# An expert feed-forward layer on one core: block 0's first product split into high and low parts, and the rounds of four engines laid in another order

### What is the reference?

```python
h = gelu(einsum('bsh,bhi->bsi', x, Wi[expert_idx]) + bi[expert_idx][:, None, :])     # 256 -> 1024
o = einsum('bsi,bih->bsh', h, Wo[expert_idx]) + bo[expert_idx][:, None, :]           # 1024 -> 256
r = o + x
mu = mean(r, -1);  var = mean(square(r - mu), -1)
y = (r - mu) * rsqrt(var + 1e-12) * gamma[expert_idx] + beta[expert_idx]
```

### What was edited?

Block 0's first product now uses the three fp32r matmuls for banks 1 to 3; bank 0 and the second product of block 0 stay in plain fp32. So ScalarE makes high parts, and VectorE low parts, of block 0's x and of its weights but for the first two chunks, ahead of the first Gelu; all counts of these parts shift by one block. The reloads of the first ring slots of weights and x wait for those parts and bank 0, where they waited for all four banks. In the rounds ScalarE does `x_high` ahead of the first Gelu and `deviations` of the older tile after the first `wo_high`; VectorE does `x_low` ahead of the first `h_low`, `centre(t-1, 0)` ahead of `finish(t-2, 1)` and of bank 1's `h_low`, and `finish(t-1, 0)` ahead of the last `wi_low`; GpSimd adds the residual of block t-1 in round t, where it added that of block t, and fetches x one block ahead instead of two. The last round has the same order without the parts of a next block; before, it had an order of its own.

```diff
         def wi_count(t, piece):
-            return 2 * (t - 1) + piece + 1
+            return 2 * t + piece + 1
+        def wi_piece(t, piece):
+            a, b = wi_half(piece)
+            return (2, b) if t == 0 and piece == 0 else (a, b)
...
         def load_wi(eng, t, e):
             if t == WI_RING:
-                eng.wait_ge(preact_ready, BANKS)
-            elif t > WI_RING:
+                eng.wait_ge(preact_ready, 1)
+            if t >= WI_RING:
                 eng.wait_ge(wi_lo_done, wi_count(t - WI_RING, 1))
...
# GpSimd, a round
-                if t == 0:
+                if t == 1:
                     pool.wait_ge(wo_lo_done[1], 1)
                     residual(0, 0)
                     residual(0, 1)
-                elif t == 1:
-                    pool.wait_ge(centred_done, 2)
-                    residual(1, 0)
-                    residual(1, 1)
                     root(0, 0)
                 else:
+                    if ahead:
+                        pool.wait_ge(x_ready, t + 2)
+                    residual(t - 1, 0)
                     root(t - 2, 1)
-                    pool.wait_ge(wo_lo_done[0], t)
-                    residual(t, 0)
                     root(t - 1, 0)
-                    pool.wait_ge(wo_lo_done[1], t)
-                    residual(t, 1)
+                    if ahead:
+                        pool.wait_ge(wo_lo_done[1], t)
+                    residual(t - 1, 1)
                 if ahead:
-                    load_x(pool, t + 2)
+                    load_x(pool, t + 1)
...
# ScalarE, a round (the last round's own order is gone)
-                wi_high(t + 1, 0)
+                if has_next:
+                    wi_high(t + 1, 0)
+                    x_high(t + 1)
                 gelu(t, 0)
                 h_high(t, 0)
+                wo_high(t, 0)
                 if t >= 3:
                     deviations(t - 2, 1)
-                x_high(t + 1)
-                wo_high(t, 0)
                 gelu(t, 1)
                 h_high(t, 1)
                 wo_high(t, 1)
                 deviations(t - 1, 0)
                 gelu(t, 2)
                 h_high(t, 2)
-                wi_high(t + 1, 1)
+                if has_next:
+                    wi_high(t + 1, 1)
                 gelu(t, 3)
                 h_high(t, 3)
...
+            wi_high(0, 0)
+            x_high(0)
+            wi_high(0, 1)
+            act.wait_ge(table_ready, 1)
+            n = entry(act, T_BLOCKS, MAX_BLOCKS, E)
             for q in range(BANKS):
                 gelu(0, q)
...
# VectorE, the last round before
-                if not has_next:
-
-                    centre(t - 2, 1)
-                    h_low(t, 0)
-                    wo_low(t, 0)
-                    finish(t - 2, 1)
-                    h_low(t, 1)
-                    wo_low(t, 1)
-                    centre(t - 1, 0)
-                    h_low(t, 2)
-                    finish(t - 1, 0)
-                    h_low(t, 3)
-                    return
# VectorE, a round
                     centre(t - 2, 1)
-                wi_low(t + 1, 0)
+                if has_next:
+                    wi_low(t + 1, 0)
+                    x_low(t + 1)
+                h_low(t, 0)
                 if t == 2:
                     finish(0, 0)
-                h_low(t, 0)
-                x_low(t + 1)
+                wo_low(t, 0)
+                centre(t - 1, 0)
                 finish(t - 2, 1)
-                centre(t - 1, 0)
-                wo_low(t, 0)
                 h_low(t, 1)
                 wo_low(t, 1)
                 h_low(t, 2)
-                wi_low(t + 1, 1)
+                finish(t - 1, 0)
+                if has_next:
+                    wi_low(t + 1, 1)
                 h_low(t, 3)
-                finish(t - 1, 0)
...
-            wi_low(1, 0)
-            x_low(1)
-            wi_low(1, 1)
+            for t in range(2):
+                wi_low(t, 0)
+                x_low(t)
+                wi_low(t, 1)
...
# TensorE
             def first_product(t, q):
+                raw = t == 0 and q == 0
...
-                        if t == 0:
+                        if raw:
                             last = nc.tensor.matmul(columns.rearrange("p (j s) -> p j s", j=QUAD), wi_in[:, 0, c, k, :],
```

More of the change, by code:

```diff
@@ L170, in expert_ffn, with wi_half @@
         block = ctx.enter_context(nc.Block())
-        def wi_piece(piece):
+        def wi_half(piece):
             return piece * IC // 2, (piece + 1) * IC // 2
+        def wi_piece(t, piece):
+            a, b = wi_half(piece)
+            return (2, b) if t == 0 and piece == 0 else (a, b)
         def wi_count(t, piece):
-            return 2 * (t - 1) + piece + 1
+            return 2 * t + piece + 1
         def flat(tile, i, chunks):
@@ L241, in load_xT @@
             if t == XT_RING:
-                eng.wait_ge(preact_ready, BANKS)
-            elif t > XT_RING:
-                eng.wait_ge(x_ready, t - XT_RING)
+                eng.wait_ge(preact_ready, 1)
+            if t >= XT_RING:
+                eng.wait_ge(x_ready, t - XT_RING + 1)
             rows = samples(eng, t)
@@ L413, in iteration @@
                     residual(0, 1)
-                elif t == 1:
-                    pool.wait_ge(centred_done, 2)
-                    residual(1, 0)
-                    residual(1, 1)
                     root(0, 0)
                 else:
+                    if ahead:
+                        pool.wait_ge(x_ready, t + 2)
+                    residual(t - 1, 0)
                     root(t - 2, 1)
-                    pool.wait_ge(wo_lo_done[0], t)
-                    residual(t, 0)
                     root(t - 1, 0)
-                    pool.wait_ge(wo_lo_done[1], t)
-                    residual(t, 1)
+                    if ahead:
+                        pool.wait_ge(wo_lo_done[1], t)
+                    residual(t - 1, 1)
                 if ahead:
-                    load_x(pool, t + 2)
+                    load_x(pool, t + 1)
             def end(t):
-                iteration(t - 2, False)
                 iteration(t - 1, False)
+                residual(t - 1, 0)
                 root(t - 2, 1)
+                residual(t - 1, 1)
                 root(t - 1, 0)
@@ L444, in _ @@
             load_x(pool, 1)
-            for t in range(MIN_BLOCKS - 2):
+            for t in range(1, MIN_BLOCKS - 1):
                 iteration(t, True)
-            from_block(pool, n, MIN_BLOCKS, lambda t, _: iteration(t - 2, True), end)
+            from_block(pool, n, MIN_BLOCKS, lambda t, _: iteration(t - 1, True), end)
         @block.scalar
@@ L454, in load_first_wi @@
                 for i in range(2):
-                    a, z = wi_piece(i)
+                    a, z = wi_half(i)
                     act.dma_start(flat(wi_in, t, (a, z)), wi[t, :, i * half:(i + 1) * half],
@@ L469, in _ @@
             load_first_wi(1)
-            act.wait_ge(table_ready, 1)
-            n = entry(act, T_BLOCKS, MAX_BLOCKS, E)
             def wi_high(t, piece):
-                if t == 1:
+                if t < 2:
                     act.wait_ge(first_wi_loaded[t][piece], 16)
@@ L478, in wi_high @@
                     act.wait_ge(wi_loaded[t % WI_RING], loads_of(t, WI_RING) - (16 if t % WI_RING < 2 else 0))
-                if t >= 3:
+                if t >= 2:
                     act.wait_ge(preact_ready, BANKS * (t - 2) + BANKS)
-                nc.scalar.activation(flat(wi_hi, t % 2, wi_piece(piece)), flat(wi_in, t % WI_RING, wi_piece(piece)),
+                nc.scalar.activation(flat(wi_hi, t % 2, wi_piece(t, piece)), flat(wi_in, t % WI_RING, wi_piece(t, piece)),
                                      ACT.Copy).then_inc(wi_hi_done, 1)
@@ L550, in iteration @@
                     return
-                if not has_next:
-                    gelu(t, 0)
-                    h_high(t, 0)
-                    wo_high(t, 0)
[L556 to L564, removed]
-                    return
-                wi_high(t + 1, 0)
+                if has_next:
+                    wi_high(t + 1, 0)
+                    x_high(t + 1)
                 gelu(t, 0)
                 h_high(t, 0)
+                wo_high(t, 0)
                 if t >= 3:
                     deviations(t - 2, 1)
-                x_high(t + 1)
-                wo_high(t, 0)
                 gelu(t, 1)
@@ L654, in wi_low @@
                 dve.wait_ge(wi_hi_done, wi_count(t, piece))
-                nc.vector.tensor_tensor(flat(wi_lo, t % 2, wi_piece(piece)), flat(wi_in, t % WI_RING, wi_piece(piece)),
-                                        flat(wi_hi, t % 2, wi_piece(piece)).bitcast(FP32), ALU.subtract).then_inc(wi_lo_done, 1)
+                nc.vector.tensor_tensor(flat(wi_lo, t % 2, wi_piece(t, piece)), flat(wi_in, t % WI_RING, wi_piece(t, piece)),
+                                        flat(wi_hi, t % 2, wi_piece(t, piece)).bitcast(FP32), ALU.subtract).then_inc(wi_lo_done, 1)
```

(18 more changed lines are left out.)

### What does the profiler show before the change?

How to read it: one execution, slowest core, us unless ns; L and a number is a source line. 1 busy time by engine, 2 the same in 40 slices (tenths; PEclk the granted TensorE clock), 3 DMA queues, 4 the chain that set the end, 5 groups by cost and what they waited for, 6 DMA issues and landing times.

```text
span 124.2 us, 2707 instructions
## 1 busy us (share of the span) xinstructions
PE 114.4 (92%) x866; PEld 110.7 (89%) x866; DVE 92.4 (74%) x185; ACT 91.4 (74%) x180; POOL 65.7 (53%) x84
## 2 busy tenths in 40 slices
PE   5989999999999989999999999999999999983910
PEld 5878888999999989999999999999999999983900
DVE  3410009989664999799799979997997997698670
ACT  2102479898994998898989889988989875965300
POOL 5033007108984598288819854982798092504420
PEclk9999999999999999999999999999999999999998
DMA  2899999999999914996699589949974200010222
GB/s 73 283 276 300 381 390 407 379 403 380 389 392 383 385 62 111 339 374 235 205 368 387 171 241 384 359 109 314 386 267 113 66 3 26 24 42 0 53 71 66
DMA packets 21399, 29.81 MB, mean 240 GB/s; under 512 B 2368, under 2 KB 11584, under 8 KB 21376
## 3 DMA queue, kind: packets, MB, share of 16 engines
q1 hardware_dynamic: 18464, 23.84, 55.9%
q10 hardware_dynamic: 2048, 3.35, 8.1%
q0 software_dynamic: 864, 2.36, 5.4%
HBM read 27.19 MB, written 2.36 MB: 238 GB/s over the span
## 4 chain that ended last, share of the span: by engine, by line
POOL 43%; DVE 15%; issue 14%; DMA 9%; PE 9%; ACT 4%; SPq 3%; POOLq 0%; DVEq 0%; ACTq 0%
POOL xs L260 15%; POOL xs L394 12%; POOL var_eps L401 8%; POOL rstd L404 7%; PE preact L822 7%; DMA params<-vectors 7%; DVE wo_r L661 6%; DVE r L680 3%; DVE centred L686 2%; DMA xT_in<-x_columns 2%; PE preact L778 2%; SPq L248 2%; DVE xs L710 2%; ACT preact L512 2%; DVE less_mean L683 1%
## 5 line engine op out<-in xcount | busy, mean ns | idle before, releaser
L858 PE MATMUL sums_ps<-wo_r,h_lo 128*128 128x256 f32 x128 | 36.7, 287 | 2.6 <-DVE h_lo L673 2.6
L825 PE MATMUL preact<-xT_r,wi_lo 128*128 128x256 f32 x128 | 36.3, 283 | 0.0
L798 PE MATMUL sums_ps<-wo_r,h_hi 128*128 128x256 f32 x128 | 36.0, 282 | 0.0
L798 PE MATMUL preact<-xT_r,wi_hi 128*128 128x256 f32 x128 | 36.0, 282 | 0.0
L799 PE MATMUL preact<-xT_r,wi_hi 128*128 128x256 f32 x128 | 36.0, 281 | 0.0
L799 PE MATMUL sums_ps<-wo_r,h_hi 128*128 128x256 f32 x128 | 36.0, 281 | 0.0
L260 POOL DMA_INDIRECT xs<-x_rows,row_of x18 | 23.8, 1324 | 18.0 <-DMA wi_in<-w_in 8.5
L394 POOL TENSOR_TENSOR xs<-xs,params 128x256 f32<-128x256 f32 x18 | 18.8, 1050 | 23.0 <-DVE wo_r L661 17.3
L655 DVE TENSOR_TENSOR wi_lo<-wi_in,wi_hi 128x1024 fp32r<-128x1024 f32 x16 | 19.4, 1215 | 11.3 <-ACT wi_hi L481 11.3
L858 PEld LDWEIGHTS sums_ps<-wo_r,h_lo 128*128 128x128 f32 x128 | 24.1, 188 | 3.2 <-DVE h_lo L673 3.2
L825 PEld LDWEIGHTS preact<-xT_r,wi_lo 128*128 128x128 f32 x128 | 24.1, 188 | 0.0
(11 more groups left out here) (70 smaller groups left out, 121.4 us busy)
## 6 DMA issues: line engine op xcount, KB each, us to landing
wo_in<-w_out SPq DMA_DIRECT2D x8, 1024.0 KB, 8.4
wi_in<-w_in SPq DMA_DIRECT2D x7, 1024.0 KB, 6.2
params<-vectors SPq DMA_DIRECT2D x9, 388.0 KB, 6.1
y_rows<-xs SPq DMA_DIRECT2D x35, 64.0 KB, 2.1
xT_in<-x_columns SPq DMA_DIRECT2D x34, 64.0 KB, 4.7
wi_in<-w_in ACTq DMA_DIRECT2D x4, 512.0 KB, 5.8
wo_in<-w_out ACTq DMA_DIRECT2D x2, 512.0 KB, 4.6
xs<-x_rows,row_of POOLq DMA_INDIRECT x18, 6.3
```

What stands on the lines that cost most here:

```text
L798: nc.tensor.matmul(columns, weight, parts[:, 0, :], start=False, stop=False)
L825: nc.tensor.matmul(columns, wi_lo[:, t % 2, c, k, :], xT_r[:, t % 2, k, 0, :], start=(k == 0), stop=False)
L858: nc.tensor.matmul(columns, h_lo[:, t % 2, c, tokens], wo_r[:, t % 2, c, 0, :], start=(c == 0), stop=False)
```

### How fast was the old version?

| | |
|---|---|
| time, median of 3 runs | 126.82 us (126.74 to 126.83) |
| the profiled execution | 125.98 us, span 124.2 us |
| TensorE matmuls (PE) | busy 114.4 us, 92% |
| VectorE (DVE) | busy 92.4 us, 74% |
| ScalarE (ACT) | busy 91.4 us, 74% |
| GpSimd (POOL) | busy 65.7 us, 53% |
| data moved | 29.81 MB, mean 240 GB/s |

### Faster or slower?

New time over old: 0.9623, so faster.

The changed kernel took 122.09 us (median; 121.6 to 123.72) against 126.78 us: ratio 0.9623, 95% interval 0.9585 to 0.9661. In a second comparison, on another occasion, it took 122.26 us against 126.62 us: ratio 0.9666, interval 0.9620 to 0.9711. So by the medians it is 4.4 to 4.7 us faster.

What follows compares the result with a forecast made beforehand. The prediction took TensorE to bound the rounds, though not near the end. Split banks (0.9 us) and the last round's waits and smaller gaps (2.4 + 0.4) summed to 3.7 us, hence 123.1 us, range 121.6 to 125.0 us.

Steps and rivals of the forecast that it cites:

- TensorE bounds the rounds, and an earlier `h_low` can't show in the middle: Middle rounds: TensorE is busy 11.00 of 11.00 us, so `h_low` ending earlier brings no gain there.
- VectorE has 0.9 us to spare per round, so `h_low` comes earlier: Rounds: VectorE has 10.06 us of work in 11.00, so a block's `h_low` should end earlier against TensorE.
- Three split banks save 0.9 us directly on TensorE's path: Block 0's first product: a split bank takes 1.42 us, a plain one 1.73, so three save 0.9 us.
- The high and low parts cost some 5 us, and the low parts are ready before bank 0 is done: Block 0's start: some 5 us of copies and subtractions, fitted in while VectorE idles and ScalarE mostly waits for banks.
- The last product loses its waits, worth 2.4 + 0.4 us: Last round: `h_low` no longer queues behind late centring; most of 2.6 us of waits go, with some 0.5 us of gaps.
- The way to the other side, VectorE stalled by an early centring and a late root: Seven rounds: `h_low` delayed 0.7 us in each, 4.9 us lost against 3.7 gained, 128.0 us; chance of slower 0.07.
- The sum: Whole kernel: 0.9 + 2.4 + 0.4 = 3.7 us gained, hence 123.1 us.

### Why was the prediction right in direction and range, and which steps failed?

**What made the kernel faster.** The new rounds did it, and most of it is the end of a loop through GpSimd: with the new rounds alone, block 0 left in plain fp32, the kernel took 122.74 us (ratio 0.9711, interval 0.9670 to 0.9752) where the whole change took 122.26 us (0.9666) and the kernel before 126.62 us. In the kernel before, GpSimd's residual waited for VectorE's `wo_low`; the root stood behind the residual, VectorE's `finish` waited for the root, and the next `wo_low` stood behind `finish` and a centring. One turn took 11.48 us, no less than TensorE's own round (11.39 to 11.44 us in the profiles in which nothing held it), so VectorE could never catch up: the last `h_low` of every block from 3 to 7 began about 5.5 us behind TensorE's fourth bank, and TensorE ran into it now and then in the rounds and above all in the last product. With nothing changed in the kernel before but GpSimd's two waits for `wo_low` taken away, the turn fell to 10.92 us, the last `h_low` came up to 3.05 us behind TensorE, and the kernel took 123.67 us against 126.88 us (0.9739, interval 0.9645 to 0.9832). That is 3.2 us, most of the gain, from an engine that is busy 53% of the span. In the changed kernel that `h_low` comes up to 1.5 us behind. Which part of the new orders brings the rest was not tried one by one.

**TensorE bounds the rounds, and an earlier `h_low` can't show in the middle: failed.** TensorE is full in most of the middle, but in the kernel before the chain that ended last passed through GpSimd for 43% of the span and through TensorE for 9%. In the middle the last `h_low` came every 11.48 us, while TensorE's rounds took 11.45 to 11.52 us: busy time alone hid that TensorE was running at another engine's pace. With the new rounds alone the stretch from block 1's first product to block 8's second got 0.80 us shorter (85.34 to 84.54 us); a single gap was 0.61 us of it (one part of the second product took 2.04 us, its neighbours 1.43). The forecast sum had nothing for this.

**VectorE has 0.9 us to spare per round, so `h_low` comes earlier: right, with the reason half seen.** The last `h_low` gained 0.74 us per round on TensorE in the changed kernel (a turn of 10.70 us against TensorE's 11.44), with VectorE busy 10.56 us of that turn. Before, VectorE had the same work and stood waiting for GpSimd's root (9.2 us in all; 1.3 us in the changed kernel). The forecast said that GpSimd leaves VectorE's loop, but not that this loop set the pace. Nor does GpSimd leave VectorE behind wholly: its first residual of a round now waits for `x_low`, its second still for `wo_low`, both VectorE's; VectorE no longer waits for what follows.

**Three split banks save 0.9 us directly on TensorE's path: the saving is there, its worth was mis-sized.** The banks do come every 1.43 instead of 1.73 us. But the whole change was only 0.48 us faster than the new rounds alone (122.26 against 122.74 us), with intervals that overlap. Against the profile of the new rounds alone, 1.18 us of a head start of 2.08 us at block 1's first product was lost in the rounds, most of it in one place: block 0's residual waited for the load of its parameters until 27.95 us, and the centring and the deviations that follow stood in front of the last Gelu and `h_low` of block 1. With block 0's split alone, on the old rounds, the trace shows the head start (2.03 us) given back whole, and the time was 126.09 us against 126.88 us, not distinguishable from no change (interval 0.9898 to 1.0007). How much of that last time is the split can't be said.

**The high and low parts cost some 5 us, and the low parts are ready before bank 0 is done: nearly.** They took 4.9 us (2.3 on ScalarE, 2.6 on VectorE). With bank 0 at the faster pace TensorE waited 0.38 us for block 0's `x_low` with the split alone; in the changed kernel its weight load waited 0.3 us.

**The last product loses its waits, worth 2.4 + 0.4 us: right in size, wrong in the main cause.** It went from 10.02 to 7.28 us, 2.74 us less. The forecast named the order of the last round (`h_low` queued behind late centring). With the old order put back in that round alone, the last product took 7.62 us, so the order there is worth 0.34 us of it; the other 2.40 us come from the smaller distance with which the side engines enter that round. With the old order kept and only GpSimd's two waits taken away it was 7.77 us. That the sum came out near is in part luck: 2.4 us was put down to the wrong cause, the split was taken too high and the middle at nothing.

**The way to the other side, VectorE stalled by an early centring and a late root:** it did not come about. In the changed kernel VectorE waited for TensorE's sums once between 40 and 107 us, 0.4 us, and never for the root. TensorE waited for data in the rounds once, 0.6 us, and that was behind the load of the parameters.

**The sum.** 0.9 + 2.4 + 0.4 = 3.7 us were forecast, and 4.4 to 4.7 us came, inside the range. The difference of the two profiled spans is 4.2 us: 2.0 at the start, -0.4 in the rounds, 2.7 in the last product, -0.1 behind it (rounded). Of the 2.0 us at the start only 0.9 (three times 1.73 - 1.43) is the split; the rest is the pace at which TensorE ran block 0 in these two runs, and not an effect of the change that any run here shows.

### What carries over to other kernels?

An engine that is full is not yet the one that sets the time: follow the chain of waits for one round, and if it closes on itself without the full engine, compare its turn with that engine's round. Watch how far the side engines run behind the main one, block by block: here a constant distance went with a loop that had no slack, a falling one with a loop that had, and what was left was paid in the last block, where nothing hid it. A saving at the front reaches the end only if the side engines' first inputs come early enough too; here part of it stopped at the load of the parameters.

### What did the runs show of the hardware?

The pace of TensorE at the start differs from run to run of one program. In one profiled run of the changed kernel the first split bank ran at 0.22 us from matmul to matmul, in the other at 0.12 us. The rows are the last four warm-up matmuls ahead of block 0, and two of that bank (start, duration; first the slower run):

```profile
6.96 1.22 PE L762 MATMUL preact<-warm 128*128 128x128 f32 x4
...
12.80 0.41 PE L782 MATMUL preact<-xT_r,wi_hi 128*128 128x256 f32 x1
13.02 0.41 PE L783 MATMUL preact<-xT_r,wi_hi 128*128 128x256 f32 x1
```

```profile
6.63 0.71 PE L762 MATMUL preact<-warm 128*128 128x128 f32 x4
...
10.41 0.28 PE L783 MATMUL preact<-xT_r,wi_hi 128*128 128x256 f32 x1
10.53 0.28 PE L809 MATMUL preact<-xT_r,wi_lo 128*128 128x256 f32 x1
```

The warm-up matmuls are the same in both and show the difference already (1.22 and 0.71 us), before anything of block 0. Of the eight profiles kept here three had the faster warm-up, all with block 0 split; five had the slower one, the four with block 0 in plain fp32 and one with it split. So what decides it is not shown. The slower pace is near half the faster, as between the two levels of the clock (1.2 and 2.4 GHz), but the granted clock is listed as 1.00 in both stretches, so this is a reading of the pace alone. Block 1's first product started at 24.60 us in the slower run and at 21.16 us in the other; block 0 itself started 0.8 us later in the slower one. The Trainium skill's page TensorE: Matmul & The Clock Gate, in the section on the clock gate, says that the switch to the full clock falls at a different matmul from run to run of one kernel; the two runs agree with that.

GpSimd's residual of one tile, the same instruction throughout, took 0.74 us in some places and 1.67 us in others of the kernel before. All six slow ones began with VectorE in `wi_lo`, a subtraction of two operands in SBUF; one of them (start, duration):

```profile
67.10 1.21 DVE L655 TENSOR_TENSOR wi_lo<-wi_in,wi_hi 128x1024 fp32r<-128x1024 f32 x1
67.23 1.67 POOL L394 TENSOR_TENSOR xs<-xs,params 128x256 f32<-128x256 f32 x1
```

The Trainium skill's page GPSIMD Engine Reference, section Specifications, says that GpSimd shares its SBUF interfaces with VectorE and contends with VectorE instructions that have two SBUF inputs. The rows agree. In the changed kernel the mean of these additions fell from 1050 to about 750 ns; that the new places are the reason was not tried by itself.
